# A ring of ten half-size staging buffers in place of two for the weight and x loads of an attention layer

### What is the reference?

```python
q = x @ Wq.T / 1024**0.25; k = x @ Wk.T / 1024**0.25; v = x @ Wv.T   # (16, 2048, 1024)
att = softmax(q_h @ k_h.T)                  # per head, 2048 x 2048
a = concat_h(att @ v_h) @ Wu.T + bu
y = layernorm(x + a)                        # no gain, no bias, eps 1e-5
s = max(max|y| over the row, 1e-6) / 127
xq = clip(round(y / s), -128, 127).astype(int8)
f = (xq @ weight_q.T) * s * weight_scale + bias     # int8 weights
out = layernorm(y + f)
```

### What was edited?

The two staging buffers are split into halves, and the halves of the two `xres` buffers and the two small buffers `dtmp` and `rdp`, which attention uses, are lent to the loads: a ring of ten slots of 128 x 512 f32 (256 KB), each with a semaphore of its own. Every f32 weight and every half of x is loaded and cast in pieces of 512 columns, twice as many as before. The int8 weight w8 still alternates between the two old buffers. In sequence 1 every load now waits for the end of all work of sequence 0, its last store included; before, only the first cast of wq did. The first users of the lent buffers in attention wait for the last cast that read from them.

```diff
+        ring8 = [stage[0][:, 0:512], stage[0][:, 512:1024],
+                 stage[1][:, 0:512], stage[1][:, 512:1024],
+                 xres[0][:, 0:512], xres[0][:, 512:1024],
+                 xres[1][:, 0:512], xres[1][:, 512:1024],
+                 dtmp[:], rdp[:]]
...
-        def load_weight(w_ap, slot, is_int8, war_pe, extra=()):
+        def load_weight(w_ap, slot, is_int8, war_pe, extra=(), dma_extra=()):
             last = 0
-            for kc in range(KC):
-                si = stage_n[0] % 2
-                stage_n[0] += 1
-                src = w_ap[128 * kc:128 * (kc + 1), :]
-                dst_st = stage[si].ap().bitcast(I8)[:, 0:D] if is_int8 else stage[si][:]
-                tl = S.emit("sync", lambda s, d=dst_st, sr=src: s.dma_start(out=d, in_=sr),
-                            waits=[stage_free[si]], sem=f"ws{si}")
-                waits = [(f"ws{si}", tl)]
-                if kc == 0:
+            nch = KC if is_int8 else 2 * KC
+            for ch in range(nch):
+                if is_int8:
+                    si = stage_n[0] % 4
+                    if si >= 2:
+                        si = si % 2
...
+                    wfree = [ring_free[2 * si], ring_free[2 * si + 1]]
+                else:
+                    fslot = stage_n[0] % 10
+                    stage_n[0] += 1
+                    kc, hh = ch // 2, ch % 2
+                    src = w_ap[128 * kc:128 * (kc + 1), 512 * hh:512 * (hh + 1)]
+                    dst = ring8[fslot]
+                    sm = RING8_SEMS[fslot]
+                    so, w_ = D * kc + 512 * hh, 512
+                    wfree = [ring_free[fslot]]
+                tl = S.emit("sync", lambda s, d=dst, sr=src: s.dma_start(out=d, in_=sr),
+                            waits=wfree + list(dma_extra), sem=sm)
+                waits = [(sm, tl)]
+                if ch == 0:
                     if war_pe:
                         waits.append(("pe", war_pe))
                     waits.extend(extra)
-                tp = S.emit("vector", lambda g, sl=slot, o=D * kc, s_=dst_st:
-                            g.tensor_copy(out=wslot[sl][:, o:o + D], in_=s_),
+                tp = S.emit("vector", lambda g, sl=slot, o=so, ww=w_, s_=dst:
+                            g.tensor_copy(out=wslot[sl][:, o:o + ww], in_=s_),
                             waits=waits, nosync=True)
...
-        def load_x_half(seq, hh):
+        def load_x_half(seq, hh, extra=(), dma_extra=()):
...
+                for qq in range(2):
+                    fslot = stage_n[0] % 10
+                    stage_n[0] += 1
+                    c0 = 1024 * hh + 512 * qq
+                    src = x_fm[seq, 128 * pc:128 * (pc + 1), c0:c0 + 512]
...
+            dx = bar if seq == 1 else ()
+            wq_ready = load_weight(wq, 0, False, None, extra=bar, dma_extra=dx)
+            wk_ready = load_weight(wk, 1, False, None, dma_extra=dx)
+            xf_ready = [load_x_half(seq, 0, dma_extra=dx),
+                        load_x_half(seq, 1, dma_extra=dx)]
...
-                        waits=[("dve", xres_free[r])], sem=f"xr{r}")
+                        waits=[("dve", xres_free[r]), borrow_free[0]],
+                        sem=f"xr{r}")
...
-                    waits=[("pe", tdn), ("act", dtmp_free[0])], nosync=True)
+                    waits=[("pe", tdn), ("act", dtmp_free[0]), borrow_free[0]],
+                    nosync=True)
...
-                    waits=[("dve", rdp_free[0])])
+                    waits=[("dve", rdp_free[0]), borrow_free[0]])
```

More of the change, by code:

```diff
@@ L33 @@
 class Sched:
-    SEMS = ("set", "ws0", "ws1", "xs0", "xs1", "xr0", "xr1", "st",
-            "pe", "act", "dve", "pool")
+    SEMS = ("set", "ws0", "ws1", "xs0", "xs1", "xr0", "xr1", "b0", "b1",
+            "b2", "b3", "st", "pe", "act", "dve", "pool")
     def __init__(self):
@@ L136, in build_program @@
         setup_ld = ("set", t_)
+        ring8 = [stage[0][:, 0:512], stage[0][:, 512:1024],
[3 more added lines that the diff above has]
+                 dtmp[:], rdp[:]]
+        RING8_SEMS = ["ws0", "ws1", "xs0", "xs1", "xr0", "xr1", "b0", "b1",
+                      "b2", "b3"]
         stage_free = [("pool", 0), ("pool", 0)]
+        ring_free = [("pool", 0)] * 10
         stage_n = [0]
+        borrow_free = [("pool", 0)]
         xres_free = [0, 0]
@@ L155, in build_program @@
         astep = [0]
-        def load_weight(w_ap, slot, is_int8, war_pe, extra=()):
+        def load_weight(w_ap, slot, is_int8, war_pe, extra=(), dma_extra=()):
             last = 0
-            for kc in range(KC):
-                si = stage_n[0] % 2
-                stage_n[0] += 1
-                src = w_ap[128 * kc:128 * (kc + 1), :]
-                dst_st = stage[si].ap().bitcast(I8)[:, 0:D] if is_int8 else stage[si][:]
-                tl = S.emit("sync", lambda s, d=dst_st, sr=src: s.dma_start(out=d, in_=sr),
-                            waits=[stage_free[si]], sem=f"ws{si}")
-                waits = [(f"ws{si}", tl)]
-                if kc == 0:
+            nch = KC if is_int8 else 2 * KC
[4 more added lines that the diff above has]
+                        si = si % 2
+                    stage_n[0] += 4 - stage_n[0] % 2 if False else 1
+                    src = w_ap[128 * ch:128 * (ch + 1), :]
+                    dst = stage[si].ap().bitcast(I8)[:, 0:D]
+                    fslot = 2 * si
+                    sm = RING8_SEMS[fslot]
+                    so, w_ = D * ch, D
+                    wfree = [ring_free[2 * si], ring_free[2 * si + 1]]
[5 more added lines that the diff above has]
+                    dst = ring8[fslot]
+                    sm = RING8_SEMS[fslot]
+                    so, w_ = D * kc + 512 * hh, 512
[4 more added lines that the diff above has]
+                if ch == 0:
                     if war_pe:
@@ L170, in load_weight @@
                     waits.extend(extra)
-                tp = S.emit("vector", lambda g, sl=slot, o=D * kc, s_=dst_st:
-                            g.tensor_copy(out=wslot[sl][:, o:o + D], in_=s_),
+                tp = S.emit("vector", lambda g, sl=slot, o=so, ww=w_, s_=dst:
+                            g.tensor_copy(out=wslot[sl][:, o:o + ww], in_=s_),
                             waits=waits, nosync=True)
-                stage_free[si] = ("dve", tp)
+                tk = ("dve", tp)
+                if is_int8:
+                    ring_free[2 * si] = tk
+                    ring_free[2 * si + 1] = tk
+                else:
+                    ring_free[fslot] = tk
+                    if fslot >= 4:
+                        borrow_free[0] = tk
@@ L175, in load_weight @@
                 last = tp
             return [("dve", last)]
-        def load_x_half(seq, hh):
+        def load_x_half(seq, hh, extra=(), dma_extra=()):
             last = 0
             for pc in range(KC):
[L181 to L192, removed]
+                for qq in range(2):
[3 more added lines that the diff above has]
+                    src = x_fm[seq, 128 * pc:128 * (pc + 1), c0:c0 + 512]
+                    d_ap = ring8[fslot]
+                    sm = RING8_SEMS[fslot]
+                    tl = S.emit("sync", lambda s, d=d_ap, sr=src:
+                                s.dma_start(out=d, in_=sr),
+                                waits=[ring_free[fslot]] + list(dma_extra), sem=sm)
+                    w = ([(sm, tl)]
+                         + (list(extra) if pc == 0 and qq == 0 else []))
+                    tp = S.emit("gpsimd", lambda g, o=2048 * pc + c0, s_=d_ap:
+                                g.tensor_copy(out=x_fmb[:, o:o + 512], in_=s_),
+                                waits=w, nosync=True)
+                    ring_free[fslot] = ("pool", tp)
+                    if fslot >= 4:
+                        borrow_free[0] = ("pool", tp)
+                    last = tp
@@ L197, in build_program @@
                                        ("act", S.t["act"]), ("st", S.t["st"])]
-            wq_ready = load_weight(wq, 0, False, None, extra=bar)
-            wk_ready = load_weight(wk, 1, False, None)
-            xf_ready = [load_x_half(seq, 0), load_x_half(seq, 1)]
+            dx = bar if seq == 1 else ()
[3 more added lines that the diff above has]
+                        load_x_half(seq, 1, dma_extra=dx)]
             def proj_fm(w_slot, w_ready, dest_sb, scale):
@@ L238, in build_program @@
             q_last_pe = proj_fm(0, wq_ready, q_sb, 2.0 ** -5)
-            wv_ready = load_weight(wv, 0, False, q_last_pe)
+            wv_ready = load_weight(wv, 0, False, q_last_pe, dma_extra=dx)
             k_last_pe = proj_fm(1, wk_ready, k_sb, None)
-            wu_ready = load_weight(wu, 1, False, k_last_pe)
+            wu_ready = load_weight(wu, 1, False, k_last_pe, dma_extra=dx)
             v_last_pe = 0
@@ L265, in build_program @@
                     p1_free[slot] = td
-            w8_ready = load_weight(w8, 0, True, v_last_pe)
+            w8_ready = load_weight(w8, 0, True, v_last_pe, dma_extra=dx)
```

### What does the profiler show before the change?

How to read it: one execution, slowest core, us unless ns; L and a number is a source line. 1 busy time by engine, 2 the same in 40 slices (tenths; PEclk the granted TensorE clock), 3 DMA queues, 4 the chain that set the end, 5 groups by cost and what they waited for, 6 DMA issues and landing times.

```text
span 2174.0 us, 24655 instructions; the slowest of 8 cores (2164.7 to 2174.0 us)
## 1 busy us (share of the span) xinstructions
PE 1622.1 (75%) x8836; PEld 531.9 (24%) x8960; DVE 785.7 (36%) x1168; ACT 1057.6 (49%) x1281; POOL 33.6 (2%) x37
## 2 busy tenths in 40 slices
PE   0578879888988988844306779898889899888343
PEld 0234412222222222211103334222222222222111
DVE  2233410134334334455522334101433433344545
ACT  0000079877878778700000000898778777786000
POOL 0300000000000000000002000000000000000000
PEclk9989989999999999966658899899999999998756
DMA  6521000000000100010055210000000010000110
GB/s 197 161 77 43 21 25 1 1 20 20 20 20 20 39 20 20 20 39 32 27 189 150 78 61 8 21 1 1 20 20 20 20 40 20 20 20 20 39 39 29
DMA packets 26037, 89.17 MB, mean 41 GB/s; under 512 B 3008, under 2 KB 5056, under 8 KB 25920
## 3 DMA queue, kind: packets, MB, share of 16 engines
q1 hardware_dynamic: 25920, 87.60, 12.8%
HBM read 70.81 MB, written 16.78 MB: 40 GB/s over the span
## 4 chain that ended last, share of the span: by engine, by line
PE 59%; DVE 15%; ACT 10%; DMA 10%; issue 6%; DVEq 0%; POOL 0%; SPq 0%; ACTq 0%; POOLq 0%
PE sc_ps L520 12%; PE op L454 12%; PE sc_ps L219 10%; PE den_ps L465 8%; ACT exp L529 8%; PE p_ps L383 7%; PE sc_ps L257 5%; PE p_ps L283 5%; DMA stage<-wq 2%; DVE amx L341 2%; DMA stage<-x_fm 2%; DMA stage<-wk 2%; ACT dtmp L477 2%; DVE wslot L172 1%; DMA stage<-wv 1%
## 5 line engine op out<-in xcount | busy, mean ns | idle before, releaser
L529 ACT ACTIVATE exp<-sc_ps 128x1024 bf16<-128x1024 f32 x1024 | 979.8, 1042 | 479.6 <-PE sc_ps L525 478.6
L520 PE MATMUL sc_ps<-q_sb,k_sb 64*128 64x512 bf16 x1024 | 402.2, 393 | 48.8 <-ACT exp L529 24.5
L454 PE MATMUL op<-exp,v_aug 128*64 128x512 bf16 x1024 | 425.7, 416 | 1.3 <-ACT exp L529 1.3
L460 PE MATMUL op<-exp,v_aug 128*64 128x512 bf16 x1024 | 425.7, 416 | 0.0
L465 PE MATMUL den_ps<-exp,ones 128*64 128x512 bf16 x1024 | 402.1, 393 | 31.5 <-ACT dtmp L477 31.5
L525 PE MATMUL sc_ps<-q_sb,k_sb 64*128 64x512 bf16 x1024 | 408.7, 400 | 0.0
L470 PE MATMUL den_ps<-exp,ones 128*64 128x512 bf16 x1024 | 403.7, 394 | 0.0
L219 PE MATMUL sc_ps<-arena,wslot 128*128 128x512 bf16 x1004 | 229.6, 390 | 178.3 <-POOL arena L189 152.5
L520 PEld LDWEIGHTS sc_ps<-q_sb,k_sb 64*128 64x128 bf16 x1024 | 95.0, 93 | 488.1 <-issue 488.1
L283 PE MATMUL p_ps<-wslot,arena 128*128 128x512 bf16 x464 | 138.4, 420 | 55.0 <-DVE arena L300 34.6
L383 PE MATMUL p_ps<-wslot,arena 128*128 128x512 bf16 x466 | 151.5, 455 | 34.2 <-DVE arena L373 15.7
(11 more groups left out here) (46 smaller groups left out, 1105.2 us busy)
## 6 DMA issues: line engine op xcount, KB each, us to landing
stage<-x_fm SPq DMA_DIRECT2D x32, 512.0 KB, 4.7
xres<-x_tm SPq DMA_DIRECT2D x32, 512.0 KB, 4.3
out<-out_t SPq DMA_DIRECT2D x32, 512.0 KB, 2.9
stage<-wq SPq DMA_DIRECT2D x16, 512.0 KB, 4.7
stage<-wk SPq DMA_DIRECT2D x16, 512.0 KB, 4.3
stage<-wv SPq DMA_DIRECT2D x16, 512.0 KB, 4.3
stage<-wu SPq DMA_DIRECT2D x16, 512.0 KB, 4.2
stage<-w SPq DMA_DIRECT2D x16, 128.0 KB, 2.0
```

Source lines behind the costliest of these rows:

```text
L454: te.matmul(op[0:64, :], v_aug[:, vo:vo + 64], exp_sb[b][:, 0:512], start=st_, stop=sp, tile_position=(0, 0), skip_group_check=True),
L460: te.matmul(op[64:128, :], v_aug[:, vo:vo + 64], exp_sb[b][:, 512:1024], start=st_, stop=sp, tile_position=(0, 64), skip_group_check=True))
L520: te.matmul(sc_ps[b][:, 0:512], k_sb[0:64, ko:ko + 128], q_sb[0:64, qo:qo + 512], start=True, stop=True),
L529: te_ = S.emit("scalar", lambda s_, b=sbuf_i, e=ebuf: s_.activation(out=exp_sb[e][:], in_=sc_ps[b][:], func=AF.Exp), waits=[("pe", t2m), ( ...
```

### What were the times without the change?

| | |
|---|---|
| median of 3 runs (range) | 2183.28 us (2179.9 to 2264.03) |
| profiled execution, its own time | 2175.56 us |
| its span on the slowest core (all cores) | 2174.0 us (2164.7 to 2174.0) |
| mean granted TensorE clock by core | 0.880 to 0.892 |
| busy: PE matmul / ACT / DVE / POOL | 75% / 49% / 36% / 2% |
| DMA read from HBM over the span | 70.81 MB |

### What was expected?

The prediction took TensorE to bound the projection stages, with stalls while data are loaded; 19 + 15 + 36 = 70 us off gave 2114 us, range 2092 to 2142 us.

### Faster or slower?

The kernel now needs 3.3% less time.

| | before | after |
|---|---|---|
| median of 10 runs | 2179.94 us | 2109.19 us |
| ratio to before, 95% interval | | 0.9671 [0.9657, 0.9685] |
| profiled execution, its own time | 2175.56 us | 2110.12 us |
| its span on the slowest core (all cores) | 2174.0 us | 2108.6 us (2088.0 to 2108.6) |
| mean granted TensorE clock by core | 0.880 to 0.892 | 0.891 to 0.898 |

The change takes 3.3% off, about 71 us. In some executions the cores of one die run at a lower granted clock and the kernel takes longer; the ratios leave these executions out. The slowest core is core 0 in the trace of before and core 7 in that of after, so the stretches between the marks of the program are better compared as means over all eight cores. They are read from the first start of a line on each core: the first Q matmul, the first exponential, the last write of `out_t` of the sequence.

A forecast was written before the change was run, and what follows sets the result against it.

The forecast's parts named there:

- The wait before the first matmul: Loads of wq, wk and half of x before each sequence's first matmul: 19 us gained in sequence 0, 15 in sequence 1.
- The deep ring: Ten 256 KB transfers in flight at the loads, claimed to hold 2.0 us per 512 KB instead of 3.1 us.
- Sequence 1 loses about 3 us: At the start of sequence 1, loads wait for the last store (2.9 us), which leaves a gain of 15 us.
- the block of casts: At wv and wu, casts shrink from about 18 to 9 us, TensorE's stall from about 12 to 3, four times: 36 us.
- w8 gains nothing: The w8 load still goes through two buffers, so no gain was claimed there.
- The restart of TensorE: TensorE's slow restart after stalls, claimed to shrink with smaller stalls; given no size and left out of the sum.
- The way to no gain: Loads before the first matmul take about 10 us longer per sequence; ends at 2182 us; within 2% had chance 0.13.

### Why was the prediction right?

The main cause of the 71 us: the loads of this kernel waited for staging space, not for the DMA engines or HBM. With two buffers of 512 KB the engines were busy about 0.65 of the time at 193 to 210 GB/s; with ten slots of 256 KB they are busy 0.95 to 1.04 of it and move 317 to 323 GB/s of weights. Two kernels show that mainly the bytes in flight set this: four slots of 256 KB (1 MB, as before) took 2166.3 us, only 0.7% under before, while four buffers of 512 KB (2 MB) took 2116.5 us, 2.8% under it, with the engines 0.97 to 0.99 busy from 10 to 30 us. The gain has two parts. The stretches before the first matmul got 19.9 + 17.8 = 37.7 us shorter, because the loads come faster; the Q, K and V stages got 16.3 + 18.3 = 34.6 us shorter, because most of wv and wu lies in SBUF when its casts may begin. With wv and wu alone put back to two buffers the first part stayed and the second went: in the mean of cores 4 to 7 the stretches before the first matmul took 55.1 and 50.5 us, as after the change, and those of Q, K and V 208.9 and 208.5 us, as before it.

Point by point, with the means over eight cores where nothing else is said:

- *The wait before the first matmul shrinks by 19 us in sequence 0 and by 15 us in sequence 1.* It shrank by 19.9 and 17.8 us. The deep ring was put at 2.0 us for each 512 KB, from the five transfers queued together at the start of the kernel before. The eight cores moved 316 GB/s of weights in the mean from 10 to 30 us, which is 524,288 B / 316 GB/s = 1.66 us, and 291 GB/s of x from 40 to 50 us, which is 1.80 us. The estimate was a little slow, the mechanism right.
- *Sequence 1 loses about 3 us, since its loads now wait for the last store.* In the chain of waits of after, core 7, the store stands alone for 3.06 us, and the first load of wq is issued at its end:

```profile
1058.07 0.82 DVE out_t L470
1058.95 3.06 DMA out<-out_t
1062.07 0.33 SPq L190
```

- *At wv and wu the block of casts shrinks from 18 to 9 us and TensorE's stall from 12 to 3 us, 36 us in all.* The blocks took 8.5 to 10.3 us on core 7, and its four stalls 4.8, 4.9, 3.1 and 3.6 us. Over all eight cores the stalls fell from 11.89 to 3.97 us in the mean, so four of them brought 31.7 us and not 36: about 4 us of each were left, not 3. With wv and wu alone put back to two buffers the stalls were 12.0 and 11.6 us again and the kernel took 1.8% less than before instead of 3.3%.
- *w8 gains nothing.* TensorE's wait for its casts was 11.7 us after and 11.3 us before, which costs 0.8 us over both sequences.
- *The restart of TensorE, left out of the sum, would cost less after smaller stalls.* It did cost less, by about 3.6 us in all. Where the granted clock stays at 1.00, the 224 matmuls that follow the stall in K or V take 48.1 us from the first start to the last. Four such stalls on each of eight cores are 32 restarts: before, all 32 were slow and took 2.0 us more than that in the mean; after, 21 were slow and 11 cost nothing, and the mean was 1.1 us. Stalls, restarts and w8 together make 31.7 + 3.6 - 0.8 = 34.5 us, against 34.6 us measured for the Q, K and V stretches. That these came so near the 36 us forecast is in part luck: the term left out made up for most of what the stalls fell short.
- *The way to no gain: 2 KB rows cost the DMA engines as much as 4 KB rows.* They do not. The kernel with four whole buffers, whose rows are 4 KB, moved 285 to 318 GB/s on the eight cores from 10 to 20 us, with full engines; the change, with 2 KB rows, 309 to 326 GB/s.

The sum came out right (70 us forecast, 71 measured), because each term was read from a wait that ended last on TensorE: whatever comes off such a wait comes off the span, as long as the next stage does not grow. Attention stayed at 802 to 805 us. The single terms were off by 0.9 to 4.3 us, and their errors went both ways; that the sum came within 1 us is luck.

The Trainium skill (DMA: Bandwidth & Descriptors, section Rules for kernel authors) asks for at least 1 MiB in one DMA for full bandwidth. Here pieces of 256 KB reached 317 to 323 GB/s once ten were in flight; the measurement decides, and what mattered was the sum in flight. The Trainium skill (HBM Reference, section Specifications (TRN2)) puts the share of one core at about 358 GB/s when both cores of an HBM domain stream. At the start of the kernel the weight windows stay below that, at 305 to 326 GB/s on the eight cores from 10 to 30 us, but in sequence 1 core 7 moved 390 GB/s from 1174.5 to 1177.6 us. No run here shows what sets either rate.

### What carries over to other kernels?

When a loading stage shows the DMA engines well under full and the issuing queue waiting for a cast to free a buffer, count the bytes in flight: here 1 MB gave about two thirds of the rate (191 to 220 GB/s), 2 MB in four pieces 286 to 307 GB/s and 2.5 MB in ten pieces 317 to 323 GB/s. Buffers that a later stage owns can be lent to the load for the time that they are idle, at the price of a wait at each end of the loan; at the start of sequence 1 it took 3.06 us here. Where a cast must wait for its target and stands before evictions in the order of one engine, stage its load as far ahead as the space allows: with ten of sixteen pieces of wv staged ahead the block of casts took 10.1 us, with two of eight 17.6 us.

### What did the runs show of the hardware that was not expected?

A short stall of TensorE is followed by a slow restart in most cases, but not in all. The granted clock is the third number from the end. Windows of before, core 0, at the end of the 12.3 us stall:

```profile
148.00:154.30 6.30, 0.00 (x0) 0.00 (x0) 2.62 (x5) 0.00 (x0) 0.00 (x0) 0.50 0.70 224
154.30:156.00 1.70, 1.62 (x4) 0.58 (x5) 1.70 (x3) 0.00 (x0) 0.00 (x0) 0.50 0.79 152
```

Windows of after, core 7, around the 4.8 us stall of sequence 0:

```profile
119.50:124.20 4.70, 0.00 (x0) 0.00 (x0) 2.42 (x6) 0.00 (x0) 0.00 (x0) 1.00 0.92 302
124.20:126.00 1.80, 1.77 (x5) 0.68 (x6) 1.68 (x3) 0.00 (x0) 0.00 (x0) 0.57 0.98 292
126.00:128.00 2.00, 2.00 (x6) 0.72 (x5) 0.29 (x1) 0.00 (x0) 0.00 (x0) 0.53 1.04 363
128.00:130.00 2.00, 2.00 (x11) 0.88 (x9) 0.76 (x2) 0.00 (x0) 0.00 (x0) 1.00 0.81 308
```

And around its 3.1 us stall of sequence 1:

```profile
1174.50:1177.60 3.10, 0.00 (x1) 0.00 (x0) 2.38 (x6) 0.00 (x0) 0.00 (x0) 1.00 1.03 390
1177.60:1179.60 2.00, 1.97 (x10) 0.93 (x11) 1.68 (x3) 0.00 (x0) 0.00 (x0) 1.00 1.05 393
```

Before, the clock is down at 0.50 (1.2 GHz) when the stall ends. In the 4.8 us stall it is still 1.00 (2.4 GHz); it falls to 0.57 and 0.53 (near the 1.2 GHz level) when the matmuls have begun again, and 5 and 6 matmuls pass where 11 pass later. After the 3.1 us stall it stays at 1.00, and 10 matmuls pass in the first 2 us. On the eight cores of after, the 11 stalls without a slow restart lasted 2.6 to 4.0 us and the 21 with one 3.2 to 6.6 us. Between 3.2 and 4.0 us both were seen; no run shows what decides there.

A busy share near 1 does not stand for one rate. With full engines the eight cores moved 305 to 326 GB/s of weights from 10 to 30 us and 263 to 308 GB/s of x from 40 to 50 us, both in pieces of 128 rows of 2 KB; the rows of x lie 8 KB apart in HBM, those of the weights 4 KB. That distance alone does not set the rate: in sequence 1, from 1105 to 1110 us, core 0 loaded x at 331 GB/s and a share of 1.04, and from 1174.5 to 1177.6 us core 7 loaded weights at 390 GB/s and 1.03. No run tells what the reason is.
